# A transformer layer in one kernel: the prologue reordered, and the routing of the first block moved and spread

## The diff under test

In the prologue, the split of Wq and Wk is done for two pairs' columns first and for the other six later; pair 1 is projected into two banks of its own; x beyond the first sequence is loaded in two parts, each behind a pair's stack copies, and the other weights ahead of them; its statistics move from steps -3 and -2 to steps 0 to 2, its reciprocal deviations to one GpSimd power a sequence. In the routing of block 0 all parts from the third on come earlier (the logits with pair 49, not 54) and some are in finer pieces, and its sum stays in its own rows of `xn`. In the other blocks most parts of the routing move by a tile.

```diff
-LOGITS_AT = 54
+LOGITS_AT = 49
-DVE_0 = {(36, EARLY): ((1, 0),), (36, 1): ((1, 1),), (37, 1): ((2, 0),), (38, EARLY): ((2, 1),), (38, 1): ((3, 0),),
...
-         (58, EARLY): ((16, 2),), (58, 1): ((16, 3),), (59, EARLY): ((16, 4),), (59, 1): ((16, 5),), (60, EARLY): ((16, 6),),
-         (60, 1): ((16, 7),), (61, EARLY): ((19, None), (20, 0), (20, 1)), (61, 1): ((21, 0), (21, 1)), (61, 2): ((23, None),),
-         (61, 3): ((24, 0), (24, 1)), (62, EARLY): ((25, 0), (25, 1)), (62, 1): ((26, 0), (26, 1)),
-         (62, 2): ((27, 0), (27, 1), (28, None))}
-PE_0 = {(53, 0): (8,), (54, 0): (11,), (63, 0): (27,)}
+DVE_0 = {(36, EARLY): ((1, 0),), (36, 1): ((1, 1),), (37, 1): ((2, 0),), (38, EARLY): ((2, 1),), (38, 1): ((3, None),),
...
+         (53, 1): ((16, 3),), (54, EARLY): ((16, 4),), (54, 1): ((16, 5),), (55, EARLY): ((16, 6),), (55, 1): ((16, 7),),
+         (56, EARLY): ((19, None),), (56, 1): ((20, 0), (20, 1)), (57, EARLY): ((21, 0),), (57, 1): ((21, 1),), (58, 1): ((23, None),),
+         (59, EARLY): ((24, 0),), (59, 1): ((24, 1),), (60, EARLY): ((25, 0),), (60, 1): ((25, 1),), (61, EARLY): ((26, 0),),
+         (61, 1): ((26, 1),), (62, EARLY): ((27, 0),), (62, 1): ((27, 1), (28, None))}
+PE_0 = {(48, 0): (8,), (49, 0): (11,), (63, 0): (27,)}
...
-DVE_N = {0: (1, 2), 1: (3,), 7: (7,), 8: (8,), 11: (12,), 15: (16,), 16: (17,), 17: (18,), 18: (19,), 19: (20,), 20: (21,),
-         21: (23,), 22: (24,), 23: (25,), 24: (26,), 25: (27,), 26: (28,)}
-POOL_N = {1: (3, 2), 4: (5,), 5: (6,), 8: (8,), 13: (14,)}
-ACT_N = {3: (4,), 4: (5,), 9: (9,), 10: (10,), 11: (11,), 14: (14,), 30: (30,)}
-PE_N = {7: (8,), 9: (11,), 25: (27,)}
+DVE_N = {0: (1, 2), 1: (3,), 7: (7,), 8: (8,), 12: (12,), 16: (16,), 17: (17,), 18: (18,), 19: (19,), 20: (20,), 21: (21,),
+         22: (23,), 23: (24,), 24: (25,), 25: (26,), 26: (27,), 27: (28,)}
+POOL_N = {1: (3, 2), 4: (5,), 5: (6,), 8: (8,), 14: (14,)}
+ACT_N = {3: (4,), 4: (5,), 9: (9, 10), 12: (11,), 14: (14,), 30: (30,)}
+PE_N = {8: (8,), 10: (11,), 25: (27,)}
...
-DVE_1 = {0: (1, 2), 1: (3,), 7: (7,), 8: (8,), 13: (12,), 17: (16,), 18: (17,), 19: (18,), 20: (19, 20), 21: (21,), 22: (23,),
-PE_1 = {9: (8,), 11: (11,), 26: (27,)}
+DVE_1 = {2: (1,), 3: (2,), 4: (3,), 9: (7,), 10: (8,), 14: (12,), 18: (16,), 19: (17,), 20: (18,), 21: (19, 20), 22: (21,),
+PE_1 = {10: (8,), 12: (11,), 26: (27,)}
...
         def proj_bank(t, which):
-            return ps8[1] if isinstance(t, int) and (t, which) == (0, 1) else ps_proj
+            return {(0, 1): ps8[1], (1, 0): ps_turn, (1, 1): ps8[2]}.get((t, which), ps_proj) if isinstance(t, int) else ps_proj
...
-            sp.dma_start(xn[:, QT:, :], xv[:, QT:, :]).then_inc(in_x, 16)
+            load_vo()
+            load_rest()
...
-                if p == -3:
-                    load_vo()
                 if p == -2:
-                    load_rest()
+                    load_later_x(QT, NT // 2, in_x[0])
+                if p == -1:
+                    load_later_x(NT // 2, NT, in_x[1])
...
+                    if s == 1 and isinstance(p, int) and (p + 1, 0) in TURN_AT:
+                        n = TURN_AT[p + 1, 0]
+                        deviations(slice(n * QT, (n + 1) * QT), A_VAR1)
...
-            step(nc.scalar.activation(wq_hi, raw_q.rearrange("p (n c) -> p n c", n=HP), ACT.Copy, scale=K ** -0.5))
-            step(nc.scalar.activation(wk_hi, raw_k.rearrange("p (n c) -> p n c", n=HP), ACT.Copy))
+            weights_qk_hi(0, 2)
...
             hi_block(0)
+            weights_qk_hi(2, HP)
...
-            weights_lo(wq_lo, wq_hi, raw_q, K ** -0.5)
+            weights_lo(wq_lo, wq_hi, raw_q, K ** -0.5, 0, 2)
+            dve.wait_ge(act_step, ACT_QK)
+            weights_lo(wk_lo, wk_hi, raw_k, 1.0, 0, 2)
             lo_block(0)
-            dve.wait_ge(act_step, ACT_QK)
-            weights_lo(wk_lo, wk_hi, raw_k)
+            weights_lo(wq_lo, wq_hi, raw_q, K ** -0.5, 2, HP)
+            weights_lo(wk_lo, wk_hi, raw_k, 1.0, 2, HP)
...
-STATS_AT = {(-3, 2): (QT, 14), (-3, 3): (14, 20), (-2, 0): (20, 26), (-2, 1): (26, NT)}
-TURN_AT = {(n + n // 2 + 1, 0): n for n in range(1, B)}
+STATS_AT = {(0, 0): (QT, 10), (0, 2): (10, 16), (1, 0): (16, 22), (1, 2): (22, 27), (2, 0): (27, NT)}
+TURN_AT = {(4, 0): 1, (5, 0): 2, (6, 0): 3, (7, 0): 4, (9, 0): 5, (10, 0): 6, (11, 0): 7}
```

More of the change, by code:

```diff
@@ L48 @@
 ROUTE_0 = 36
-LOGITS_AT = 54
+LOGITS_AT = 49
 EARLY = 4
-DVE_0 = {(36, EARLY): ((1, 0),), (36, 1): ((1, 1),), (37, 1): ((2, 0),), (38, EARLY): ((2, 1),), (38, 1): ((3, 0),),
-         (39, 1): ((3, 1),), (49, EARLY): ((7, 0),), (49, 1): ((7, 1),), (50, EARLY): ((8, 0),), (50, 1): ((8, 1),),
-         (53, 1): ((12, 0), (12, 1)), (55, EARLY): ((15, 0),), (55, 1): ((15, 1),), (57, EARLY): ((16, 0),), (57, 1): ((16, 1),),
-         (58, EARLY): ((16, 2),), (58, 1): ((16, 3),), (59, EARLY): ((16, 4),), (59, 1): ((16, 5),), (60, EARLY): ((16, 6),),
-         (60, 1): ((16, 7),), (61, EARLY): ((19, None), (20, 0), (20, 1)), (61, 1): ((21, 0), (21, 1)), (61, 2): ((23, None),),
-         (61, 3): ((24, 0), (24, 1)), (62, EARLY): ((25, 0), (25, 1)), (62, 1): ((26, 0), (26, 1)),
-         (62, 2): ((27, 0), (27, 1), (28, None))}
@@ L60 @@
-POOL_0 = {(37, 1): (2,), (40, 1): (3,), (44, 1): (5,), (48, 1): (6,), (51, 1): (8,), (56, 1): (14,)}
-ACT_0 = {(41, 3): (4,), (42, 3): (5,), (51, 3): (9,), (52, 3): (10,), (53, 0): (11,), (54, 0): (14,), (63, 0): (30,)}
-PE_0 = {(53, 0): (8,), (54, 0): (11,), (63, 0): (27,)}
-DVE_N = {0: (1, 2), 1: (3,), 7: (7,), 8: (8,), 11: (12,), 15: (16,), 16: (17,), 17: (18,), 18: (19,), 19: (20,), 20: (21,),
-         21: (23,), 22: (24,), 23: (25,), 24: (26,), 25: (27,), 26: (28,)}
-POOL_N = {1: (3, 2), 4: (5,), 5: (6,), 8: (8,), 13: (14,)}
@@ L68 @@
-ACT_N = {3: (4,), 4: (5,), 9: (9,), 10: (10,), 11: (11,), 14: (14,), 30: (30,)}
-PE_N = {7: (8,), 9: (11,), 25: (27,)}
-DVE_1 = {0: (1, 2), 1: (3,), 7: (7,), 8: (8,), 13: (12,), 17: (16,), 18: (17,), 19: (18,), 20: (19, 20), 21: (21,), 22: (23,),
-         23: (24,), 24: (25,), 25: (26,), 26: (27,), 27: (28,)}
-POOL_1 = {3: (3,), 4: (2,), 5: (5,), 6: (6,), 8: (8,), 15: (14,)}
-ACT_1 = {4: (4,), 5: (5,), 10: (9,), 11: (10,), 13: (11,), 16: (14,), 30: (30,)}
-PE_1 = {9: (8,), 11: (11,), 26: (27,)}
+DVE_0 = {(36, EARLY): ((1, 0),), (36, 1): ((1, 1),), (37, 1): ((2, 0),), (38, EARLY): ((2, 1),), (38, 1): ((3, None),),
+         (44, EARLY): ((7, 0),), (44, 1): ((7, 1),), (45, EARLY): ((8, None),), (48, 1): ((12, 0), (12, 1)),
+         (50, EARLY): ((15, 0),), (50, 1): ((15, 1),), (52, EARLY): ((16, 0),), (52, 1): ((16, 1),), (53, EARLY): ((16, 2),),
+         (53, 1): ((16, 3),), (54, EARLY): ((16, 4),), (54, 1): ((16, 5),), (55, EARLY): ((16, 6),), (55, 1): ((16, 7),),
+         (56, EARLY): ((19, None),), (56, 1): ((20, 0), (20, 1)), (57, EARLY): ((21, 0),), (57, 1): ((21, 1),), (58, 1): ((23, None),),
+         (59, EARLY): ((24, 0),), (59, 1): ((24, 1),), (60, EARLY): ((25, 0),), (60, 1): ((25, 1),), (61, EARLY): ((26, 0),),
+         (61, 1): ((26, 1),), (62, EARLY): ((27, 0),), (62, 1): ((27, 1), (28, None))}
@@ new lines @@
+POOL_0 = {(37, 1): (2,), (39, 1): (3,), (42, 1): (5,), (43, 1): (6,), (45, 1): (8,), (51, 1): (14,)}
+ACT_0 = {(40, 3): (4,), (41, 3): (5,), (46, 3): (9,), (47, 3): (10,), (48, 0): (11,), (49, 0): (14,), (63, 0): (30,)}
+PE_0 = {(48, 0): (8,), (49, 0): (11,), (63, 0): (27,)}
+DVE_N = {0: (1, 2), 1: (3,), 7: (7,), 8: (8,), 12: (12,), 16: (16,), 17: (17,), 18: (18,), 19: (19,), 20: (20,), 21: (21,),
+         22: (23,), 23: (24,), 24: (25,), 25: (26,), 26: (27,), 27: (28,)}
+POOL_N = {1: (3, 2), 4: (5,), 5: (6,), 8: (8,), 14: (14,)}
@@ L79 @@
+ACT_N = {3: (4,), 4: (5,), 9: (9, 10), 12: (11,), 14: (14,), 30: (30,)}
+PE_N = {8: (8,), 10: (11,), 25: (27,)}
+DVE_1 = {2: (1,), 3: (2,), 4: (3,), 9: (7,), 10: (8,), 14: (12,), 18: (16,), 19: (17,), 20: (18,), 21: (19, 20), 22: (21,),
+         23: (23,), 24: (24,), 25: (25,), 26: (26,), 27: (27,), 28: (28,)}
+POOL_1 = {4: (3, 2), 6: (5,), 7: (6,), 10: (8,), 16: (14,)}
+ACT_1 = {5: (4,), 6: (5,), 11: (9, 10), 14: (11,), 16: (14,), 31: (30,)}
+PE_1 = {10: (8,), 12: (11,), 26: (27,)}
 PE_TAIL_UP = {2: ((64, 0), (64, 1)), 3: ((64, 2), (64, 3))}
@@ L170, in layer @@
         ya = tiles4(take(S))
-        x2_0 = tiles4(take(S))
+        work_a = tiles4(take(S))
         assert top[0] <= xT_hi_at + dead
@@ L210, in layer @@
         in_x0 = sem("in_x0")
-        in_x = sem("in_x")
+        in_x = [sem("in_x_near"), sem("in_x_far")]
         in_qk = sem("in_qk")
@@ L297, in halves @@
             return [rows[:, i * QT * E:(i + 1) * QT * E] for i in range(2)]
-        work_0 = halves(xn[:, 0:QT, :]) + halves(ya)
+        work_0 = halves(work_a) + halves(ya)
         def work(m):
@@ L304, in x2 @@
         def x2(m):
-            return x2_0 if isinstance(m, int) and m == 0 else xn[:, m * QT:(m + 1) * QT, :]
+            return xn[:, m * QT:(m + 1) * QT, :]
         def sfc(m):
@@ L313, in max_bank @@
         def max_bank(pair, q):
```

(103 more changed lines are left out.)

## What the kernel has to compute

```python
def layernorm(x, eps): ...                      # over the last axis
# attention, 16 heads of 64, post-norm inside
n = layernorm(x, 1e-5)
q, k, v = (einsum('bsd,dhk->bshk', n, W) + b for W, b in ((Wq, bq), (Wk, bk), (Wv, bv)))
attn = softmax(einsum('bqhk,bshk->bhqs', q, k) / 8)
y = n + einsum('bqhk,hkd->bqd', einsum('bhqs,bshk->bqhk', attn, v), Wo) + bo
x = x + layernorm(y, 1e-3) * gamma + beta
# 64 experts of width 64, routed, and a shared one of width 128
t = layernorm(x, 1e-5)
scores = sigmoid(t @ router_w.T)
# 8 groups of 8 experts: the 4 groups with the largest sum of their two best
# (scores + e_bias) stay, of them the 8 best experts; weights = scores / sum * 2.5
h = silu(t @ Wg[e]) * (t @ Wu[e]) * coef[:, e]
x = x + sum_e h @ Wd[e] + (silu(t @ SWg) * (t @ SWu)) @ SWd
```

## The kernel as it stood

| | before |
|---|---|
| time, median of 3 runs | 1265.94 us (1265.72 to 1266.32) |
| profiled execution: its time, its span | 1265.58 us, 1263.8 us |
| PE busy | 1220.7 us, 97% |
| DVE busy | 1070.0 us, 85% |
| POOL busy | 990.9 us, 78% |
| ACT busy | 885.2 us, 70% |
| mean granted TensorE clock | 0.99 |
| DMA: bytes, share of the 16 engines | 150.50 MB, 50.5% |

### Profiler output for the unedited kernel

The page is one execution under the profiler, slowest core; times in us unless marked ns, Lnnn a source line. Parts: engine busy times, 40 slices in busy tenths (PEclk is TensorE's granted clock), DMA queues, the critical chain, the costliest instruction groups (busy, mean ns, idle before and its releaser), DMA issues. The chain is left out here.

```text
span 1263.8 us, 33478 instructions
## 1 busy us (share of the span) xinstructions
PE 1220.7 (97%) x12473; PEld 684.2 (54%) x12473; DVE 1070.0 (85%) x1965; ACT 885.2 (70%) x1586; POOL 990.9 (78%) x1218
## 2 busy tenths in 40 slices
PE   3999999999999999999999899999999999999998
PEld 0466666666666666666666644444444444444443
DVE  6788888888888998898999879797878878787875
ACT  4788877777777777777777576666666666666654
POOL 2788888888888998999888487778686867677665
PEclk7899999999999999999999999999999999999999
DMA  7455565655654655655565353444444444444442
GB/s 186 100 108 113 100 118 108 111 112 114 105 115 110 118 111 113 105 117 107 104 109 103 72 155 118 149 131 142 135 138 130 147 127 144 125 136 127 140 142 86
DMA packets 186862, 152.60 MB, mean 121 GB/s; under 512 B 104720, under 2 KB 143952, under 8 KB 186704
## 3 DMA queue, kind: packets, MB, share of 16 engines
q1 hardware_dynamic: 186704, 150.50, 50.5%
HBM read 80.16 MB, written 3.15 MB: 66 GB/s over the span
## 5 line engine op out<-in xcount | busy, mean ns | idle before, releaser
L1175 PE MATMUL bank<-arena 128*128 128x65 f16 (+3 forms) x12344 | 1209.4, 263 | 22.8 <-DVE arena L1055 7.1
L1175 PEld LDWEIGHTS bank<-arena 128*128 128x128 f16 (+2 forms) x12344 | 669.7, 98 | 550.0 <-issue 86.0
L570 POOL TENSOR_TENSOR arena<-arena 128x512 f16<-128x512 f32 x504 | 537.3, 1091 | 84.4 <-ACT arena L723 83.9
L608 POOL TENSOR_TENSOR arena<-arena 128x256 f16<-128x256 f32 x528 | 343.1, 674 | 126.0 <-ACT arena L784 121.5
L723 ACT ACTIVATE arena<-bank 128x512 f32<-128x512 f32 x512 | 291.6, 595 | 122.8 <-PE bank L1175 110.0
L1046 DVE TENSOR_REDUCE arena<-bank 128x2 f32<-128x1024 f32 x256 | 311.5, 1218 | 45.8 <-PE bank L1175 45.6
L784 ACT ACTIVATE arena<-arena 128x512 f16<-128x512 f32 x264 | 164.6, 623 | 93.4 <-DVE arena L1140 93.1
L1140 DVE TENSOR_TENSOR arena<-arena,bank 128x512 f32<-128x512 f32 x264 | 181.6, 688 | 51.9 <-ACT bank L779 30.0
L1132 DVE TENSOR_TENSOR arena<-arena,bank 128x512 f32<-128x512 f32 x256 | 173.9, 679 | 34.5 <-PE bank L1175 34.2
L779 ACT ACTIVATE bank<-bank 128x512 f32<-128x512 f32 x264 | 153.3, 581 | 70.7 <-PE bank L1175 70.3
L1055 DVE SCALAR_TENSOR_TENSOR arena<-bank,arena 128x512 f16<-128x512 f32 x128 | 95.5, 746 | 20.4 <-ACT arena L713 20.2
(11 more groups left out here) (106 smaller groups left out, 368.9 us busy)
## 6 DMA issues: line engine op xcount, KB each, us to landing
arena<-coef_rows SPq DMA_DIRECT2D x512, 128.0 KB, 2.9
arena<-arena SPq DMA_DIRECT2D x256, 128.0 KB, 2.5
arena<-arena SPq DMA_DIRECT2D x64, 256.0 KB, 3.1
arena<-in_L_attn_x SPq DMA_DIRECT2D x9, 256.0 KB, 3.9
arena<-in_L_ffn_Wg SPq DMA_DIRECT2D x32, 64.0 KB, 2.4
arena<-in_L_ffn_Wu SPq DMA_DIRECT2D x32, 64.0 KB, 2.2
arena<-in_L_ffn_Wd SPq DMA_DIRECT2D x32, 64.0 KB, 2.2
arena<-arena SPq DMA_TRANSPOSE x128, 3.5
```

Of the source, the lines that this page charges most:

```text
L570: last = pool.tensor_tensor(num_lo[:, u % 2, s, h, :], num[:, u % 2, s, h, :], num_hi[:, u % 2, s, h, :, 1], ALU.subtract)
L608: last = pool.tensor_tensor(hid_lo[:, r, at], hid[:, r, at], hid_hi[:, r, at], ALU.subtract)
L1175: return nc.tensor.matmul(out_, lhsT, rhs, start=start, stop=stop, skip_group_check=True)
```

## Timing with the edit

Change in run time: -0.4%.

The kernel after takes 1261.4 us (1260.73 to 1262.02) against 1266.34 us beside it, a ratio of 0.996 with an interval of 0.9949 to 0.9971. It is faster by 4.9 us, where 13 us were forecast. The profiled span is 1259.1 us against 1263.8.

What follows compares the result with a forecast made beforehand. TensorE was taken to set the pace in the attention pairs and expert blocks, with time gained where it idles. 1265.9 - 5 (fill) - 6.5 (blocks) - 1.5 (end of attention) = 1253 us, range 1246 to 1261.

Steps and rivals of the forecast that it cites:

- The blocks: Expert blocks: later turn of normalised rows and earlier ScalarE second half remove 6.5 of 7.7 us of PE waits.
- The statistics go into pairs 0 to 2 and should fit: First attention pairs: VectorE has no sums and few contexts there yet, so the moved statistics should fit.
- way to the other side: First pairs, seven blocks: moved statistics, powers, routing add PE waits (5 us; 1.3 us twice each), about 1271 us; slower 0.06.
- The fill: Start of kernel: earlier copies of pairs 0 and 1 bring the first exponential from 35.83 to 30.5 us, 5 us gained.
- The end of the attention: 690 to 730 us, 6.4 us of PE idle: block 0's routing, started five pairs earlier and spread, returns 1.5 us.

## Review

### Why the prediction missed

**The main cause.** The kernel gained 4.9 us where 13 were forecast. The change is faster because of the routing tables of blocks 1 to 7. In each of the six blocks whose routing follows these tables TensorE came to the turn of the normalised rows for the router and waited 1.28 us until ScalarE had finished them; the new tables have the turn one tile (2 us) later and the rows earlier. From the second block on the blocks follow one another at 65.76 us instead of 67.27. With these four tables alone the kernel took 1257.09 us against 1266.65; with the turn's entry alone 1260.4 us. All the rest of the change takes 4.3 us back, because one step of the attention pipeline became 6.7 us longer; with GpSimd held during the operations that caused this the whole change took 1256.94 us, so the rest adds nothing that these runs can tell from nothing.

**The blocks, forecast 6.5 us: right in the mechanism, short in size.** The traces show 8.5 us. The forecast took the waits that the profile names, 7.7 us in six, and left a part standing. The wait went whole, and a block became 1.51 us shorter where the wait was 1.28; with the turn's entry alone it became 1.2 us shorter, and what gives the other 0.3 us was not taken apart.

**"The statistics go into pairs 0 to 2 and should fit": wrong, and the largest miss.** The forecast moved the statistics of the later sequences from the prologue into the first attention pairs and put their cost there at nothing. The statistics proper kept their 0.21 us a tile. The variance behind them did not: seven operations on 28 columns took 1.2 us in the prologue, where GpSimd was idle, and 4.7 us in pair 2, where GpSimd is busy for 4.78 us of the 5 (65 to 70 us). Three of them took 1.04 to 1.07 us each, against 0.20, each to the end of a GpSimd subtraction; two more took 0.38 and 0.91 us, to the end of a GpSimd cast and of the next subtraction. With GpSimd held by a wait until they were done, six of the seven took 0.18 to 0.20 us and the kernel 1256.94 us, 4.5 us less than the change. The Trainium skill has this under "SBUF — State Buffer", section "SBUF: two separate sides": a VectorE operation with two SBUF inputs and a GpSimd operation that reads SBUF exclude each other for a whole instruction. The traces agree with it, to the end of the very subtraction: the first operation in the held kernel, the one that began before the hold, ended at 67.42 us and the subtraction at 67.36. The trace before had a sign of it: VectorE's subtraction from the arena (L1100, 128x512) takes 0.68 us at its shortest and 0.97 at the median in the pairs, the one of the same shape that reads a bank (L1106) 0.68 on average.

The 4.7 us stood right ahead of the split of v, for which the next projection waits. TensorE idled 4.17 us, and its granted clock fell to 0.50 (1.2 GHz) and was back only between 75 and 80 us, which by the estimate from busy time and clock cost 2.6 us more; with the wait at 1.48 us it stayed at 1.00. The step took 17.03 us against 10.31. The prediction named waits from the moved statistics and powers only as its way to the other side, with 5 us in the first pairs; one step cost 6.7. The same passage adds 1.3 us at two places in each of seven blocks. Against the forecast of 1253 us these terms make 1276 us and not the 1271 that it gives, and in the trace after TensorE's waits from 740 us on come to 3.4 us in all.

**The fill, forecast 5 us: the links misjudged, and the 2.2 us that came are not theirs.** The forecast was that the first pairs' copies would start earlier and bring the first exponential from 35.83 to 30.5 us. It came at 37.13 us, later than before. Four links were misjudged. Pair 0's copies came 0.5 us earlier and not 1.5: from ScalarE's first weight split to their issue the way became 1.3 us shorter (6.33 us against 7.61), but the weights landed 0.8 us later (the split began at 8.70 us, not 7.93). Second, the copies took 1.0 us longer to land, in a stretch where the other weights and pair 1's copies are now on the way too: from 15 to 20 us the DMA engines were busy for 0.99 of the time, where it was 0.55. No run takes these loads away, so that they cause it is likely and not shown. Third, pair 1's copies did come early, 6.2 us, but they had held up little: before, pair 1's maxima at 30.50 us waited only 0.21 us for a DMA. TensorE works in order, and ahead of these maxima stands pair 2's second projection, behind pair 0's maxima and the copy and split of its first projection; it started at 28.72 us against 28.83. Last, the router's part moved ahead of the first scores, with a wait of 2.28 us in front of it. With that part put back the first exponential came at 33.60 us and the kernel took 1261.14 us, so the earlier exponential brought nothing that the times show.

What shortened the fill by 2.2 us up to the maximum row of pair 3 is not less waiting: TensorE's idle time grew by 1.1 us there, and its busy time fell by 3.3 us, with the granted clock at 0.99 from 32 to 42 us where it was 0.53. Part of the busy time is also work that only moved: the turn of sequence 1 (0.60 us at 60.32 us before) now comes at 86.26 us. The forecast has neither term. What brought the clock back earlier was not tested, and in kernels with the same code up to there it comes back at different times, so how much of the 2.2 us is luck stays open.

**The end of the attention, forecast 1.5 us for spreading block 0's routing: 2.7 us came** between pair 62's maximum row and block 0's sum. In the 40 us behind that row TensorE's idle time fell from 6.4 to 1.9 us, and later waits for GpSimd (2.4 us in three, 0.8 in one before) took some of it back. Against it stand 0.7 us lost between pairs 12 and 62, where block 0's routing now starts its parts earlier. No run changed these tables alone.

**Open.** 1.4 us were lost between pairs 4 and 12, with no idle time of TensorE in either trace. Before, a step with a turn of a later sequence takes 10.97 us and one without 10.54; after, it is 11.11 and 10.54. Seven turns lie there now and six before, so 0.4 us is the turn of sequence 1 that moved here, and the rest is 0.14 us in each of seven steps, which also hold a GpSimd power now; no run took these apart.

### What to carry to other kernels

Work that is cheap in an idle prologue has another price in a full pipeline: before moving a chain of small VectorE operations with all operands in SBUF, look at what GpSimd does in the new place, and allow for each of them up to one GpSimd operation (here 1.04 to 1.07 us in place of 0.20 for three of seven). If an engine issues in order, making a later stage's data ready early gains nothing while an earlier wait stands ahead of it in the same queue. And where a table staggers engines, the one that comes too early by a fraction of a step pays that fraction in every round; here one number in a table was worth 6 us.

### What was unexpected

An added wait made a kernel 4.5 us faster: GpSimd lost about 1.1 us, VectorE won 2.7 us, and TensorE kept its clock. The granted clock fell to 0.50 behind a single idle stretch of 4.17 us in an otherwise full pipeline, and stayed at 1.00 behind one of 1.48 us in the same place; with the variance behind the split of v it fell to 0.50 for a shorter time behind one of 2.91 us. By the estimate above more than a third of the damage was the clock and not the wait. And a stretch can become shorter while its idle time grows: the fill did, with the clock back at its full level earlier.
